# The second expert layer with activations as the stationary operand, in a fused attention and mixture-of-experts block

## The chip, the cores and the metric

The kernel runs on eight cores of one Trainium2 chip. Each core works on one sequence of the batch (512 tokens of 128 values), with all weights for itself; nothing is exchanged between cores. The metric is the device time of the slowest core in microseconds.

## The reference, cut to what matters

```python
x = L0_attn_x                                     # (8, 512, 128)
x = x + attn(layernorm(x))                        # 16 heads of 8, causal, its own residual inside
# the expert layer, on layernorm(x):
gate = x2 @ W_gate                                # (tokens, 8)
kth  = second largest gate of each token
mask = softmax(where(gate >= kth, gate, -inf))    # two experts per token, the others 0
h = relu(x2 @ W1[e] + b1[e])                      # every expert, H = 512
y = h @ W2[e] + b2[e]                             # (tokens, 8, 128)
x = x + (y * mask[..., None]).mean(over experts)
```

All eight experts are computed for all tokens; the mask, divided by 8, weighs their outputs. With the mask of a token written m[e], the last line is x + sum over e of m[e] * (h @ W2[e]) + sum over e of m[e] * b2[e].

## The kernel before

The attention runs in eight stages (two halves of the tokens by four groups of four heads). The expert layer follows and overlaps with the last stage of it. Both expert matrices are split into a rounded high part and a low part of type fp32r (w_hi, w_lo), and so are the layer's inputs (x2_hi, x2_lo) and the hidden values (h_hi, h_lo). Each product is the sum of three matmuls: low by high, high by low, high by high.

The list SUMS (line 58) holds 14 pairs of an expert and a stretch of tokens: experts 0 to 4 on the first half of 256 tokens, the same on the second half, experts 5 and 6 on all 512, expert 7 on each half. The hidden size of 512 is cut into C = 4 chunks of 128, which gives NCH = 56 chunks (line 61), 48 of 256 tokens and 8 of 512. Chunk n = 4m + c is piece c of sum m.

For a chunk, step L1 on TensorE (lines 1110 to 1127) makes the hidden values with features on partitions and tokens as columns, in one of four banks. HID on ScalarE or VectorE adds the bias, applies relu, and writes h_hi (rounded) and hr (full). HL on GpSimd, for one chunk in four on VectorE (line 537), writes h_lo = hr - h_hi. L2 on TensorE (lines 1128 to 1146) takes a 128x128 piece of w2 as the stationary operand and the hidden values of all tokens of the chunk as the moving one, so its sums have model dimensions on partitions and tokens as columns. Four chunks accumulate in one of two sum banks. The ring for hidden values has RING = 12 entries; a HID waits until L2 of the chunk twelve before it is done.

When a sum is done, CB on VectorE (lines 940 to 955) adds the bias b2 (a scalar per partition in this layout) and multiplies by the mask of the expert, then adds into y_sum. As tokens lie along the columns, the mask must stand on all 128 partitions: m_t (8 by 512) is stored to memory and read back broadcast over the partitions by SyncE's queue (lines 571 to 583), into junk for experts 0 and 1 and into unused parts of p for the others. At the end, OT transposes y_sum back to tokens on partitions (lines 1147 to 1150), VectorE adds the residual x1 (line 959), and SyncE stores two halves of 128 KB (line 586).

The order is written out by hand. tensor_plan (line 170) puts slot n of the stage as: placed steps of TENSOR_BY, L2 of chunk n, L1 of chunk n + LAG + 1 = n + 10. TENSOR_BY, SCALAR_BY, VECTOR_BY and POOL_BY (lines 135 to 139) give the slots of the steps for the second half's attention output, norm (X1, XN2, X2T), gate (GT, GE) and mask (MKT). vector_plan puts CB of sum m at its index 4m + 13. Other lines named below: 982 is the warm-up of TensorE, 1032 the matmuls for the row maxima, 1043 part of the step NMT, 1102 the gate matmul GT, 844 the reduction for the maxima.

Of the kernel before, what the change touches and what calls it, by code (L numbers as in the profile page):

```python
# [19 lines left out]
P = 128  # L20
# [114 lines left out]
TENSOR_BY = {("NT", 7): 0, ("AT", 1): 2, ("WO", 1): 3, ("X2T", 1): 8, ("GT", 1): 10, ("MKT", 1): 15}  # L135
SCALAR_BY = {("AT", 1): 11, ("X2T", 1): 17, ("GE", 1): 22, ("MKT", 1): 27}
VECTOR_BY = {("NT", 7): 7, ("X1", 1, 0): 12, ("X1", 1, 1): 12, ("X1", 1, 2): 13, ("X1", 1, 3): 13, ("XN2", 1): 14,
             ("X2L", 1): 17, ("GT", 1): 19, ("GE", 1): 20}
# [5 lines left out]
        "scalar", "scalar", "scalar", "scalar"]  # L144

# [24 lines left out]
def tensor_plan():  # L170

    plan = [("WARM", WARM), ("YT", 0), ("WARM", FILLER), ("KP", 0), ("QP", 0), ("WARM", FILLER)]
    plan += spreads(0) + spreads(1)[:1] + mx(0) + mx(1) + spreads(2)[:1] + mx(2) + spreads(1)[1:] + mx(3)
    plan += [("WARM", 4), ("NMT", 0)] + [step for m in range(HG, HG + LEAD) for step in mx(m)]
    for t, h, scores in slots():
        late = t // G
        before = (t - 1) // G
        parts = [("PV", t - 1, b) for b, at in enumerate(PV_AT[before]) if at == h] if t > 0 else []
        if h == NMT_AT[late] and t < LAST:
            plan.append(("NMT", t + 1))  # L180
        if h == NT_AT[late] and t > 1:
            plan.append(("NT", t - 2))
        if (t, h) == (0, 1):
            plan.append(("YT", 1))
        first = scores[:1] + [("ST", t, h, 0)] if MX_FIRST[late] and t + h > 0 else [("ST", t, h, 0)] + scores[:1]
        plan += first + parts[:1] + scores[1:]
        if late:
            plan.append(("ST", t, h, 1))
        plan += parts[1:] + placed(TENSOR_AT, (t, h))
    plan += [("NT", LAST - 1), ("L1", FILL)] + [("PV", LAST, b) for b in range(4)] + [("L1", n) for n in range(FILL + 1, LAG + 1)]  # L190
    for n in range(NCH):
        plan += placed(TENSOR_BY, n)
        plan.append(("L2", n))
        if n + LAG + 1 < NCH:
            plan.append(("L1", n + LAG + 1))
    plan += [("OT", 0), ("OT", 1)]
    return plan


def scalar_plan():  # L200
# [14 lines left out]
    for n in range(FILL + 1, NCH):  # L215
        plan += placed(SCALAR_BY, n)
        if HID_ON[n] == "scalar":
            plan.append(("HID", n))
        plan += split(W_CHUNKS, len(W_HEADS), n, "scalar")
    return by_heads(plan)  # L220


def vector_plan():
# [20 lines left out]
    plan += [("OT", 0), ("OT", 1)]  # L244
# [22 lines left out]
WORK_STEPS = ("B1T", "YT", "KP", "QP", "VP", "KS", "QS", "NMT", "NT", "AT", "WO", "X2T", "GT", "MKT", "OT")  # L267
# [27 lines left out]
def moe_block_kernel(nc, x, ln_w, ln_b, wqkv, wo, w_gate, w1, b1, w2, b2, out):  # L295
# [5 lines left out]
    masks = nc.dram_tensor("masks", [E, S], F32, kind="Internal").ap()  # L301

    with ExitStack() as ctx:
# [26 lines left out]
        b_s = sb("b_s", [E * C + E, P])  # L330
        b_t = sb("b_t", [P, E * C + E])
# [47 lines left out]
        later_masks = p_rows[:, (RING - 4) * S:(RING - 4 + E - 2) * S].rearrange("p (e s) -> p e s", s=S)  # L379
        mb = [junk[:, e, :] for e in range(2)] + [later_masks[:, e, :] for e in range(E - 2)]  # L380
# [14 lines left out]
        b_loaded = sem("b_loaded")  # L395
        consts_loaded = sem("consts_loaded")
# [49 lines left out]
        masks_stored = sem("masks_stored")  # L446
        masks_loaded = [[sem(f"masks_loaded{half}{part}") for part in range(2)] for half in range(2)]
# [21 lines left out]
        def sum_read(n):  # L469

            n = min(n, len(SUMS) - 1)
            return (y_ready, n + 1) if SUMS[n][0] == 0 else (masked_ready, sum(e > 0 for e, _, _ in SUMS[:n + 1]))
# [8 lines left out]
        def work_read(step):  # L481
# [16 lines left out]
                "MKT": (m_t_ready, n + 1),  # L498
            }[k]
# [43 lines left out]
        def _(sp):  # L543
# [4 lines left out]
            sp.dma_start(b_s[E * C:E * C + E, :], b2).then_inc(b_loaded, 16)  # L548
# [22 lines left out]
            for half in range(2):  # L571

                cols = slice(half * HALF, half * HALF + HALF)
                sp.wait_ge(m_t_ready, half + 1)
                sp.dma_start(masks[:, cols], m_t[:, cols]).then_inc(masks_stored, 16)
                sp.wait_ge(masks_stored, 16 * (half + 1))
                for part, (first, to) in enumerate(((0, junk), (2, later_masks))):
                    if half == 0 and part == 1:

                        sp.wait_ge(o_copied, LAST + 1)  # L580
                    count = 2 if part == 0 else E - 2
                    source = masks[first:first + count, cols].rearrange("(a e) s -> a e s", a=1).broadcast_to([P, count, HALF])
# [4 lines left out]
            sp.wait_ge(out_stored, 32)  # L587
# [69 lines left out]
        def _(act):  # L657
# [3 lines left out]
            def one(step):  # L661
# [7 lines left out]
                elif k == "B1T":  # L669
                    work_full(act, step)  # L670
                    a.activation(b_t[:, :], bank_of(step)[:, 0:E * C + E], copy).then_inc(b_t_ready, 1)
# [69 lines left out]
                elif k == "GE":  # L741
# [3 lines left out]
                    a.activation(gexp[:, tiles, :], gate[:, tiles, :], ACT.Exp).then_inc(gexp_ready, 1)  # L745
                elif k == "MKT":
# [3 lines left out]
                elif k == "HID":  # L750
# [4 lines left out]
                    if n >= RING:  # L755
                        act.wait_ge(l2_done, n - RING + 1)
# [11 lines left out]
        def _(dve):  # L768
            v = nc.vector

            def one(step):
# [153 lines left out]
                elif k == "HID":  # L925
# [4 lines left out]
                    if n >= RING:  # L930
                        dve.wait_ge(l2_done, n - RING + 1)
# [8 lines left out]
                elif k == "CB":  # L940
# [3 lines left out]
                    cols = slice(first, first + tokens)  # L944
                    dve.wait_ge(l2_done, C * n + C)
                    for half in range(first // HALF, (first + tokens) // HALF):
                        dve.wait_ge(masks_loaded[half][0 if e < 2 else 1], 16)
                    whole = y_sum if e == 0 else masked
                    if n > 0:
                        dve.wait_ge(y_ready, n)  # L950
# [5 lines left out]
                elif k == "OT":  # L956
                    half = step[1]
                    work_full(dve, step)
                    v.tensor_tensor(ob[:, 2 * half:2 * half + 2, :], bank_of(step)[:, 0:HALF].rearrange("p (t d) -> p t d", t=2),
                                    x1[:, 2 * half:2 * half + 2, :], ALU.add).then_inc(ob_ready, 1)  # L960
# [5 lines left out]
        def _(pe):  # L966
# [7 lines left out]
            def one(step):  # L974
# [8 lines left out]
                elif k == "B1T":  # L983
                    rows = E * C + E
                    pe.wait_ge(b_loaded, 32)
# [142 lines left out]
                elif k == "L2":  # L1128
                    n = step[1]
                    m, e, c, first, tokens = CHUNKS[n]  # L1130
                    bank = sum_banks[m % 2][:, 0:tokens]
                    if c == 0:
# [54 lines left out]
```

## Time and profile before

| | |
|---|---|
| median of 3 runs | 126.36 us (126.19 to 126.78) |
| the profiled execution, time | 125.36 us |
| its span (slowest core, first to last instruction) | 123.6 us |
| spans of the eight cores | 120.2 to 123.6 us |
| TensorE busy | 110.0 us, 89% |
| VectorE busy | 99.4 us, 80% |
| GpSimd busy | 89.8 us, 73% |
| ScalarE busy | 79.0 us, 64% |

PE is TensorE's matmul, PEld its weight load, which has records of its own. DVE is VectorE, ACT ScalarE, POOL GpSimd, SP SyncE; an engine's name with a q is its queue. Times in the rows are microseconds from the start of the span, unless marked ns. A duration of a matmul is modelled and longer than the distance to the next one; the starts are to be read.

### The profile page before, as it was taken

The page shows a single profiled execution, that of the slowest core. Times are in us where ns is not written, and L with a number is a line of the kernel's source. Part 1 is how long each engine was busy: PE and PEld are TensorE (multiplying, and loading weights), DVE is VectorE, ACT ScalarE, POOL GpSimd, SP SyncE. Part 2 cuts the span into 40 slices and gives each one's busy share as a digit, 9 for nine tenths or more (in the row PEclk, how much of TensorE's full clock was granted, in tenths as well). Part 3 has the DMA queues.
Part 4 walks back from the last instruction along what each step waited for, and adds up shares of the span by engine and source line. Part 5 has one row for each costly group of instructions (what it writes and reads, how often), then busy time and mean ns, then how long its engine had stood idle before and what let it go on. Part 6 is the DMA issues. An engine that isn't in the chain of part 4 may idle for free.

```text
span 123.6 us, 2762 instructions; the slowest of 8 cores (120.2 to 123.6 us)
## 1 busy us (share of the span) xinstructions
PE 110.0 (89%) x847; PEld 91.7 (74%) x847; DVE 99.4 (80%) x299; ACT 79.0 (64%) x186; POOL 89.8 (73%) x115
## 2 busy tenths in 40 slices
PE   4879989999999699999799999889798499999971
PEld 4767779886877457756667889689797488988860
DVE  5596979777999487796887768999991699899981
ACT  2215658866967877687575577795799368976200
POOL 7399939788878566648426825979999599999800
PEclk9999999999999999999999999999999999999998
DMA  2530010134643516150150257000019900000002
GB/s 85 134 129 0 11 35 11 48 102 131 200 123 100 156 38 152 27 166 0 23 152 3 34 104 185 22 0 3 11 33 63 229 14 0 0 5 0 0 0 85
DMA packets 10429, 8.07 MB, mean 65 GB/s; under 512 B 1144, under 2 KB 9392, under 8 KB 10416
## 3 DMA queue, kind: packets, MB, share of 16 engines
q1 hardware_dynamic: 9984, 7.71, 25.3%
q10 hardware_dynamic: 432, 0.20, 0.6%
q8 instruction: 7, 0.11, 0.4%
q14 instruction: 6, 0.05, 0.2%
HBM read 6.84 MB, written 0.28 MB: 58 GB/s over the span
## 4 chain that ended last, share of the span: by engine, by line
PE 65%; DVE 10%; DMA 8%; issue 7%; ACT 6%; SPq 2%; POOL 1%; ACTq 0%
PE pv_ps L1074 8%; PE shared L1032 7%; PE st_ps L1057 6%; PE shared L1125 5%; DMA w_raw<-in_w_dram 5%; PE shared L1127 4%; PE shared L1126 4%; PE pv_ps L1143 3%; PE pv_ps L1146 3%; DMA early<-in_x_dram 3%; PE pv_ps L1144 3%; PE st_ps L1146 2%; PE st_ps L1144 2%; PE st_ps L1143 2%; PE shared L971 2%
## 5 line engine op out<-in xcount | busy, mean ns | idle before, releaser
L844 DVE CUSTOM_DVE_ANT_0 junk<-shared,mask 128x128 f32<-128x128 f32 (+1 forms) x64 | 28.8, 488 | 6.9 <-PE shared L1032 5.1
L719 ACT ACTIVATE p<-st_ps 128x384 f32<-128x384 f32 (+1 forms) x48 | 24.4, 528 | 6.7 <-PE st_ps L1057 6.4
L638 POOL TENSOR_SCALAR_AFFINE_SELECT p<-p 128x256 f32<-128x256 f32 x32 | 13.4, 428 | 12.7 <-ACT p L719 12.6
L644 POOL TENSOR_TENSOR w_lo<-w_raw,w_hi 128x512 fp32r<-128x512 f32 x16 | 20.7, 1295 | 1.8 <-ACT w_hi L731 1.4
L1032 PE MATMUL shared<-kz,q 128*128 128x128 f32 (+1 forms) x64 | 20.4, 369 | 0.7 <-DVE qn L844 0.5
L1057 PE MATMUL st_ps<-q,kz 128*128 128x256 f32 x96 | 19.1, 281 | 0.0
L1057 PEld LDWEIGHTS st_ps<-q,kz 128*128 128x128 f32 x96 | 15.7, 189 | 3.2 <-ACT p L719 1.2
L537 POOL TENSOR_TENSOR kz<-p,kz 128x256 fp32r<-128x256 f32 (+1 forms) x15 | 14.7, 995 | 2.8 <-DVE p L936 2.8
L1125 PE MATMUL shared<-x,w_lo 128*128 128x256 f32 (+1 forms) x44 | 14.0, 318 | 2.1 <-DVE p L936 1.5
L1032 PEld LDWEIGHTS shared<-kz,q 128*128 128x128 f32 x64 | 10.6, 189 | 5.2 <-issue 3.9
L757 ACT ACTIVATE kz<-shared,b_t 128x256 fp32r<-128x256 f32 (+1 forms) x17 | 8.6, 503 | 8.8 <-PE shared L1127 8.8
L1074 PE MATMUL pv_ps<-p,v_op 128*32 128x256 f32 (+1 forms) x192 | 13.0, 354 | 0.4 <-ACT o_sb L726 0.4
L1127 PE MATMUL shared<-x,w_hi 128*128 128x256 f32 (+1 forms) x44 | 13.0, 295 | 0.0
L1126 PE MATMUL shared<-x,w_hi 128*128 128x256 f32 (+1 forms) x44 | 13.0, 294 | 0.0
L537 POOL TENSOR_TENSOR kq<-p,q 128x256 fp32r<-128x256 f32 (+1 forms) x12 | 11.2, 954 | 1.7 <-DVE p L936 1.7
L537 POOL TENSOR_TENSOR kz<-early,kz 128x256 fp32r<-128x256 f32 x15 | 12.3, 841 | 0.0
L1125 PEld LDWEIGHTS shared<-x,w_lo 128*128 128x128 f32 x44 | 8.3, 188 | 3.6 <-DVE p L936 2.3
L955 DVE TENSOR_TENSOR attn<-attn,o_sb 128x256 f32<-128x256 f32 (+1 forms) x12 | 8.7, 727 | 0.4
L761 ACT ACTIVATE p<-shared,b_t 128x256 f32<-128x256 f32 (+1 forms) x17 | 9.0, 531 | 0.0
L1126 PEld LDWEIGHTS shared<-x,w_hi 128*128 128x128 f32 x44 | 8.3, 189 | 0.2
L982 PE MATMUL st_ps<-ident 128*128 128x128 f32 x34 | 7.0, 377 | 1.6 <-POOL ident L598 1.6
L1127 PEld LDWEIGHTS shared<-x,w_hi 128*128 128x128 f32 x44 | 8.3, 188 | 0.2
(143 smaller groups left out, 303.3 us busy)
## 6 DMA issues: line engine op xcount, KB each, us to landing
w_raw<-in_w_dram SPq DMA_DIRECT2D x8, 512.0 KB, 4.5
p<-masks SPq DMA_DIRECT2D x2, 768.0 KB, 9.1
kz<-x SPq DMA_DIRECT2D x24, 32.0 KB, 1.9
junk<-masks SPq DMA_DIRECT2D x2, 256.0 KB, 6.5
early<-in_x_dram SPq DMA_DIRECT2D x2, 128.0 KB, 3.2
out_dram<-xr SPq DMA_DIRECT2D x2, 128.0 KB, 1.9
wqkv_s<-in_wqkv_dram ACTq DMA_DIRECT2D x1, 192.0 KB, 3.1
wo_s<-in_wo_dram SPq DMA_DIRECT2D x1, 64.0 KB, 3.4
```

The source lines that it names most:

```text
L537: engine.tensor_tensor(h_lo[n % RING][:, 0:tokens], hr[n % RING][:, 0:tokens], h_hi[n % RING][:, 0:tokens].bitcast(F32), ALU.subtract).the ...
L638: g.affine_select(out=v, in_=v, compare_op=ALU.is_ge, fill=0.0, base=0, pattern=[[0, 2], [1, P]], channel_multiplier=-1).then_inc(p_masked, 1)
L644: g.tensor_tensor(w_lo[:, n, part], w_raw[:, at % WRAW, part], w_hi[:, n, part].bitcast(F32), ALU.subtract).then_inc(w_lo_ready, 1)
L719: a.activation(p[:, s % 2, h, 4 * u:4 * u + w // P, :].rearrange("p b q -> p (b q)"), st_ps[:, n % 2, 0:w], ACT.Exp, scale=scale).then_inc ...
L761: a.activation(hr[n % RING][:, 0:tokens], l1_banks[L1_BANK[n]][:, 0:tokens], ACT.Relu, bias=b_t[:, e * C + c:e * C + c + 1]).then_inc(hidd ...
L844: last = v.tensor_tensor_reduce(out=junk[:, n % 2, at:at + w], in0=bank_of(step)[:, at:at + w], in1=mask[:, S - w:S], op0=ALU.add, op1=ALU ...
L1032: last = t.matmul(bank_of(step)[:, at:at + w], q1[:, g, i * P:(i + 1) * P], kz[:, g, h, 0:w], start=True, stop=True)
L1057: last = t.matmul(st_ps[:, n % 2, at:at + tiles * P], kz[:, g, h, j * P:(j + 1) * P], q2[:, s % 2, first:first + tiles * P], start=True, s ...
L1074: last = t.matmul(pv_ps[R * h:R * h + R, s % 2, first:first + tiles * P], v_op[:, j, HG * g + h, :], p[:, s % 2, h, 4 * u + at // P:4 * u ...
L1125: t.matmul(bank, w1_of(w_lo, e, c), x2_hi[:, cols], start=True, stop=False)
L1126: t.matmul(bank, w1_of(w_hi, e, c), x2_lo[:, cols], start=False, stop=False)
L1127: t.matmul(bank, w1_of(w_hi, e, c), x2_hi[:, cols], start=False, stop=True).then_inc(l1_filled, 1)
```

## The change

L2 is turned round: a 128x128 tile of hidden values (128 tokens) is the stationary operand, and the 128x128 piece of w2 is the moving one. A chunk of 256 tokens takes two such units, one of 512 takes four, each of three matmuls of 128 columns. Sums have tokens on partitions. The order inside a sum is by tile, then by chunk c; slot n of the plan holds two units (four for the sums of 512 tokens). CB becomes one operation per tile: x1 = sum * m_tok[e] + x1, with the mask as a scalar per partition taken from m_tok. The bias part is a small matmul BM of m_t by b2 for each half, added into x1 by VectorE. The masks' way through memory, y_sum, masked, the transposes OT and the buffer ob are gone. The output is stored straight from x1, in three transfers: tiles 0 and 1, and tile 2, by SyncE, tile 3 by ScalarE. b2 is loaded into its own buffer instead of into rows of b_s. The waits on the ring follow the new order (l2_ended).

```diff
-TENSOR_BY = {..., ("MKT", 1): 15}
+TENSOR_BY = {..., ("MKT", 1): 15, ("BM", 0): 24, ("BM", 1): 30}
-             ("X2L", 1): 17, ("GT", 1): 19, ("GE", 1): 20}
+             ("X2L", 1): 17, ("GT", 1): 19, ("GE", 1): 20, ("BM", 0): 38, ("BM", 1): 44}
...
+def tiles_of(first, tokens):
+    return range(first // P, (first + tokens) // P)
...
     for n in range(NCH):
         plan += placed(TENSOR_BY, n)
-        plan.append(("L2", n))
+        m, part = divmod(n, C)
+        tiles = tiles_of(*SUMS[m][1:])
+        units = [("L2", m, i, c) for i in tiles for c in range(C)]
+        plan += units[part * len(tiles):part * len(tiles) + len(tiles)]
         if n + LAG + 1 < NCH:
             plan.append(("L1", n + LAG + 1))
-    plan += [("OT", 0), ("OT", 1)]
...
+        def l2_count(m, i, c):
+            e, first, tokens = SUMS[m]
+            return C * (sum(len(tiles_of(*before[1:])) for before in SUMS[:m]) + i - first // P) + c + 1
+
+        def l2_ended(n):
+            m, c = divmod(n, C)
+            return l2_count(m, tiles_of(*SUMS[m][1:])[-1], c)
...
-            for half in range(2):
-                cols = slice(half * HALF, half * HALF + HALF)
-                sp.wait_ge(m_t_ready, half + 1)
-                sp.dma_start(masks[:, cols], m_t[:, cols]).then_inc(masks_stored, 16)
-                sp.wait_ge(masks_stored, 16 * (half + 1))
...
-                    sp.dma_start(to[:, :, cols], source).then_inc(masks_loaded[half][part], 16)
-            for half in range(2):
-                sp.wait_ge(ob_ready, half + 1)
-                sp.dma_start(out_t[:, 2 * half:2 * half + 2, :], ob[:, 2 * half:2 * half + 2, :]).then_inc(out_stored, 16)
+            for tiles in ((0, 1), (2,)):
+                sp.wait_ge(acc_ready, acc_last(tiles))
+                sp.dma_start(out_t[:, tiles[0]:tiles[-1] + 1, :], x1[:, tiles[0]:tiles[-1] + 1, :]).then_inc(out_stored, 16)
...
+                elif k == "STORE":
+                    act.wait_ge(acc_ready, acc_last((3,)))
+                    act.dma_start(out_t[:, 3, :], x1[:, 3, :]).then_inc(out_stored, 16)
...
-                        act.wait_ge(l2_done, n - RING + 1)
+                        act.wait_ge(l2_done, l2_ended(n - RING))
...
-                    v.scalar_tensor_tensor(out=whole[:, cols], in0=sum_banks[n % 2][:, 0:tokens], scalar=b_t[:, E * C + e:E * C + e + 1],
-                                           in1=mb[e][:, cols], op0=ALU.add, op1=ALU.mult).then_inc(y_ready if e == 0 else masked_ready, 1)
-                    if e > 0:
-                        dve.wait_ge(*sum_read(n))
-                        v.tensor_tensor(y_sum[:, cols], y_sum[:, cols], masked[:, cols], ALU.add).then_inc(y_ready, 1)
+                    dve.wait_ge(l2_done, l2_count(n, tiles_of(first, tokens)[-1], C - 1))
+                    for i in tiles_of(first, tokens):
+                        if acc_before(step, (i,)) > 0:
+                            dve.wait_ge(acc_ready, acc_before(step, (i,)))
+                        v.scalar_tensor_tensor(out=x1[:, i, :], in0=sum_banks[n % 2][:, i * P - first:i * P - first + P],
+                                               scalar=m_tok[:, i, e:e + 1], in1=x1[:, i, :], op0=ALU.mult, op1=ALU.add).then_inc(acc_ready, 1)
...
-                    h, l = h_hi[n % RING][:, 0:tokens], h_lo[n % RING][:, 0:tokens]
-                    t.matmul(bank, w2_of(w_lo, e, c), h, start=(c == 0), stop=False)
-                    t.matmul(bank, w2_of(w_hi, e, c), h, start=False, stop=False)
+                    t.matmul(bank, h_hi[n % RING][:, cols], w2_of(w_lo, e, c), start=(c == 0), stop=False)
+                    t.matmul(bank, h_hi[n % RING][:, cols], w2_of(w_hi, e, c), start=False, stop=False)
                     pe.wait_ge(*lo_done(n))
-                    t.matmul(bank, w2_of(w_hi, e, c), l, start=False, stop=(c == C - 1)).then_inc(l2_done, 1)
+                    t.matmul(bank, h_lo[n % RING][:, cols], w2_of(w_hi, e, c), start=False, stop=(c == C - 1)).then_inc(l2_done, 1)
...
+                elif k == "BM":
+                    half = step[1]
+                    pe.wait_ge(m_t_ready, half + 1)
+                    pe.wait_ge(b2_loaded, 16)
+                    for i in range(2):
+                        at = half * HALF + i * P
+                        last = t.matmul(bank[:, i * P:(i + 1) * P], m_t[:, at:at + P], b2_s[:, :], start=True, stop=True)
+                    last.then_inc(work_filled, 1)
```

## Rows read from the trace of the kernel before

**Rows 1.** The page, part 1: engine, busy us, share of the span, instructions.
```profile
PE 110.0 (89%) x847; PEld 91.7 (74%) x847; DVE 99.4 (80%) x299; ACT 79.0 (64%) x186; POOL 89.8 (73%) x115
```

**Rows 2.** Busy time by stretch: length, engines' busy us (instructions), clock, DMA share, GB/s.
```profile
97.40:119.00 21.60, 21.60 (x137) 19.52 (x138) 20.72 (x32) 12.92 (x26) 18.52 (x17) 1.00 0.07 21
12.00:24.00 12.00, 11.16 (x84) 10.14 (x88) 10.45 (x58) 8.80 (x24) 9.24 (x12) 1.00 0.09 24
```

**Rows 3.** Timeline of TensorE's matmuls: start, duration, line, out<-in, stationary, moving.
```profile
70.42 0.36 PE L1143 MATMUL st_ps<-kz,w_lo 128*128 128x256 f32 x1
...
74.61 0.28 PE L1143 MATMUL pv_ps<-kz,w_lo 128*128 128x256 f32 x1
...
77.22 0.28 PE L1127 MATMUL st_ps<-x,w_hi 128*128 128x256 f32 x1
...
108.71 0.39 PE L1143 MATMUL st_ps<-kz,w_lo 128*128 128x512 f32 x1
...
109.41 0.28 PE L1125 MATMUL shared<-x,w_lo 128*128 128x256 f32 x1
...
116.36 0.28 PE L1143 MATMUL st_ps<-kz,w_lo 128*128 128x256 f32 x1
...
119.07 0.28 PE L1146 MATMUL pv_ps<-kz,w_hi 128*128 128x256 f32 x1
```

**Rows 4.** TensorE's waits after 70 us: in total, times, longest.
```profile
PE pv_ps L1143 <- DVE attn L951: 2.0, 1, 2.0
PE shared L1125 <- DVE p L936: 1.5, 3, 0.7
...
PE shared L971 <- DVE xr L888: 0.4, 1, 0.4
```

**Rows 5.** Timeline of VectorE, the combine of the second half's first sum.
```profile
96.84 0.48 DVE L951 SCALAR_TENSOR_TENSOR attn<-pv_ps,b_t,junk 128x256 f32<-128x256 f32 x1 [3.54 <-issue]
```

**Rows 6.** DMA issues, the masks of experts 2 to 7: KB each, us to landing.
```profile
p<-masks SPq DMA_DIRECT2D x2, 768.0 KB, 9.1
```

**Rows 7.** Timeline of weight loads beside short matmuls; several in a row are one line.
```profile
59.08 0.52 PEld L1102 LDWEIGHTS shared<-wg_s,x_t 128*128 128x128 f32 x4 [0.54 <-issue]
...
14.29 0.98 PEld L982 LDWEIGHTS st_ps<-ident 128*128 128x128 f32 x8
...
41.79 0.31 PEld L1043 LDWEIGHTS shared<-ident_r,qn 128*128 128x128 f32 x2
```

**Rows 8.** Timeline of weight loads, two matmuls of one chunk on one piece of w_hi.
```profile
94.87 0.19 PEld L1126 LDWEIGHTS st_ps<-x,w_hi 128*128 128x128 f32 x1
94.99 0.19 PEld L1127 LDWEIGHTS st_ps<-x,w_hi 128*128 128x128 f32 x1
```

**Rows 9.** VectorE's groups by form: busy us, mean ns, idle before.
```profile
L951 DVE SCALAR_TENSOR_TENSOR o_sb<-pv_ps,b_t,p 128x256 f32<-128x256 f32 x4 | 1.9, 474 | 0.3 <-PE pv_ps L1146 0.3
...
L955 DVE TENSOR_TENSOR attn<-attn,o_sb 128x256 f32<-128x256 f32 x10 | 6.9, 694 | 0.3
...
L844 DVE CUSTOM_DVE_ANT_0 junk<-shared,mask 128x128 f32<-128x128 f32 x16 | 4.6, 290 | 2.4 <-PE shared L1043 1.2 <-PE shared L1032 0.7 <-issue 0.2
```

**Rows 10.** Timeline of the tail on VectorE; the span ends at 123.6 us.
```profile
119.39 0.48 DVE L951 SCALAR_TENSOR_TENSOR o_sb<-pv_ps,b_t,p 128x256 f32<-128x256 f32 x1 [0.27 <-PE pv_ps L1146]
...
120.93 0.42 DVE L959 TENSOR_TENSOR xr<-shared,x 128x256 f32<-128x256 f32 x1 [0.26 <-PE shared L971]
```

**Rows 11.** Timeline of short matmuls, in narrow windows that part merged ones.
```profile
41.91 0.23 PE L1043 MATMUL shared<-ident_r,qn 128*128 128x128 f32 x1
...
41.97 0.27 PE L1043 MATMUL shared<-ident_r,qn 128*128 128x128 f32 x1
...
12.07 0.33 PE L1032 MATMUL shared<-kz,q 128*128 128x128 f32 x1 [0.23 <-ACT q L704]
...
12.24 0.39 PE L1032 MATMUL shared<-kz,q 128*128 128x256 f32 x2
```

**Rows 12.** Timeline of weight loads, the first warm-up.
```profile
1.57 3.92 PEld L982 LDWEIGHTS st_ps<-ident 128*128 128x128 f32 x18 [1.57 <-POOL ident L598]
```

More of the change, by code:

```diff
@@ L265, with acc_before, acc_last, acc_after @@
 PE_PLAN = tensor_plan()
-WORK_STEPS = ("B1T", "YT", "KP", "QP", "VP", "KS", "QS", "NMT", "NT", "AT", "WO", "X2T", "GT", "MKT", "OT")
+ACC_OPS = []
+for _step in vector_plan():
+    if _step[0] == "CB":
+        ACC_OPS += [(_step, (i,)) for i in tiles_of(*SUMS[_step[1]][1:])]
+    elif _step[0] == "BM":
+        ACC_OPS.append((_step, tuple(tiles_of(_step[1] * HALF, HALF))))
+def acc_before(step, tiles):
+    at = ACC_OPS.index((step, tiles))
+    return max([n + 1 for n in range(at) if set(ACC_OPS[n][1]) & set(tiles)], default=0)
+def acc_last(tiles):
+    return max(n + 1 for n, op in enumerate(ACC_OPS) if set(op[1]) & set(tiles))
+def acc_after(step):
+    return max(n + 1 for n, op in enumerate(ACC_OPS) if op[0] == step)
+WORK_STEPS = ("B1T", "YT", "KP", "QP", "VP", "KS", "QS", "NMT", "NT", "AT", "WO", "X2T", "GT", "MKT", "BM")
 WORK_AT = {s: n for n, s in enumerate(s for s in PE_PLAN if s[0] in WORK_STEPS)}
@@ L329, in moe_block_kernel @@
         wg_s = sb("wg_s", [P, E])
-        b_s = sb("b_s", [E * C + E, P])
-        b_t = sb("b_t", [P, E * C + E])
+        b_s = sb("b_s", [E * C, P])
+        b_t = sb("b_t", [P, E * C])
+        b2_s = sb("b2_s", [E, D])
         w_raw = sb("w_raw", [P, WRAW, 2 * H])
@@ L445, in moe_block_kernel @@
         m_t_ready = sem("m_t_ready")
-        masks_stored = sem("masks_stored")
-        masks_loaded = [[sem(f"masks_loaded{half}{part}") for part in range(2)] for half in range(2)]
         w_hi_ready = {engine: sem(f"w_hi_ready_{engine}") for engine in ("scalar", "vector")}
@@ L469, in sum_read @@
         def sum_read(n):
-            n = min(n, len(SUMS) - 1)
-            return (y_ready, n + 1) if SUMS[n][0] == 0 else (masked_ready, sum(e > 0 for e, _, _ in SUMS[:n + 1]))
+            return acc_ready, acc_after(("CB", n))
         def bank_of(step):
@@ L498, in work_read @@
                 "MKT": (m_t_ready, n + 1),
+                "BM": (acc_ready, acc_after(step)) if k == "BM" else None,
             }[k]
@@ L570, in _ @@
                                  w2_t[:, e:e + 2, :, :]).then_inc(w_loaded[n], 16)
-            for half in range(2):
-                cols = slice(half * HALF, half * HALF + HALF)
-                sp.wait_ge(m_t_ready, half + 1)
-                sp.dma_start(masks[:, cols], m_t[:, cols]).then_inc(masks_stored, 16)
-                sp.wait_ge(masks_stored, 16 * (half + 1))
[L577 to L582, printed above, removed]
-                    sp.dma_start(to[:, :, cols], source).then_inc(masks_loaded[half][part], 16)
-            for half in range(2):
-                sp.wait_ge(ob_ready, half + 1)
-                sp.dma_start(out_t[:, 2 * half:2 * half + 2, :], ob[:, 2 * half:2 * half + 2, :]).then_inc(out_stored, 16)
-            sp.wait_ge(out_stored, 32)
+            for tiles in ((0, 1), (2,)):
+                sp.wait_ge(acc_ready, acc_last(tiles))
+                sp.dma_start(out_t[:, tiles[0]:tiles[-1] + 1, :], x1[:, tiles[0]:tiles[-1] + 1, :]).then_inc(out_stored, 16)
+            sp.wait_ge(out_stored, 48)
         @block.gpsimd
@@ L670, in one @@
                     work_full(act, step)
-                    a.activation(b_t[:, :], bank_of(step)[:, 0:E * C + E], copy).then_inc(b_t_ready, 1)
+                    a.activation(b_t[:, :], bank_of(step)[:, 0:E * C], copy).then_inc(b_t_ready, 1)
                 elif k == "YT":
@@ L943, in one @@
                     e, first, tokens = SUMS[n]
[L944 to L950, printed above, removed]
-                    v.scalar_tensor_tensor(out=whole[:, cols], in0=sum_banks[n % 2][:, 0:tokens], scalar=b_t[:, E * C + e:E * C + e + 1],
-                                           in1=mb[e][:, cols], op0=ALU.add, op1=ALU.mult).then_inc(y_ready if e == 0 else masked_ready, 1)
-                    if e > 0:
-                        dve.wait_ge(*sum_read(n))
-                        v.tensor_tensor(y_sum[:, cols], y_sum[:, cols], masked[:, cols], ALU.add).then_inc(y_ready, 1)
-                elif k == "OT":
+                    dve.wait_ge(l2_done, l2_count(n, tiles_of(first, tokens)[-1], C - 1))
[5 more added lines that the diff above has]
+                elif k == "BM":
                     half = step[1]
                     work_full(dve, step)
-                    v.tensor_tensor(ob[:, 2 * half:2 * half + 2, :], bank_of(step)[:, 0:HALF].rearrange("p (t d) -> p t d", t=2),
-                                    x1[:, 2 * half:2 * half + 2, :], ALU.add).then_inc(ob_ready, 1)
+                    tiles = slice(2 * half, 2 * half + 2)
+                    if acc_before(step, tuple(tiles_of(half * HALF, HALF))) > 0:
+                        dve.wait_ge(acc_ready, acc_before(step, tuple(tiles_of(half * HALF, HALF))))
+                    v.tensor_tensor(x1[:, tiles, :], bank_of(step)[:, 0:HALF].rearrange("p (t d) -> p t d", t=2), x1[:, tiles, :],
+                                    ALU.add).then_inc(acc_ready, 1)
             for step in vector_plan():
@@ L983, in one @@
                 elif k == "B1T":
-                    rows = E * C + E
-                    pe.wait_ge(b_loaded, 32)
+                    rows = E * C
+                    pe.wait_ge(b_loaded, 16)
                     t.transpose(bank[:, 0:rows], b_s[:, :], ident[0:rows, 0:rows]).then_inc(work_filled, 1)
@@ L1128, in one @@
                 elif k == "L2":
[L1129 to L1132, printed above, removed]
+                    m, i, c = step[1:]
+                    n = C * m + c
+                    e, first, tokens = SUMS[m]
+                    cols = slice(i * P - first, i * P - first + P)
+                    bank = sum_banks[m % 2][:, cols]
+                    if c == 0 and i == first // P:
                         if m == 0:
```

25 lines of the change are left out of this document (8 added, 17 removed).

## The prediction, made blind

> **What bounds the kernel now.** I read the page's busy shares first: TensorE is at 89% of the span [rows 1]. That is an average, so the second reading is the busy time by stretch: from 97.4 to 119.0 us TensorE is busy in all 21.60 us, VectorE in 20.72, GpSimd in 18.52, at a granted clock of 1.00, that is 2.4 GHz [rows 2]. The change touches this expert stage, and there TensorE is the longest engine, with the others close behind. The third reading is TensorE's timeline, by the distance between starts, since ends are modelled. The second layer's first matmul starts at 70.42, its last at 119.07: 48.65 us [rows 3]. The fourth is who TensorE waited for in that stretch: 2.0 us for the combine, 1.5 us in three waits for VectorE's copies of hidden values, 0.4 us for the second normalisation [rows 4]. The profile counts idle time from a modelled end; a matmul lasts 0.28 there where the next starts 0.11 later, so each of the five costs 0.17 more: 3.9 + 0.85 = 4.7 us. Real work is 48.65 - 4.7 = 43.9 us. The largest wait has a cause that the change removes: VectorE sat 3.54 us before the first combine of the second half [rows 5], which needs a mask that comes through memory, and such a mask transfer takes 9.1 us to landing [rows 6].
>
> **What a matmul costs here.** Each 128x256 matmul starts 0.1135 us after the last (74.61 to 77.22, 23 steps) to 0.118 us (116.36 to 119.07, 23 steps), a 128x512 one 0.233 (108.71 to 109.41, three) [rows 3]. The layer has 48 chunks of 256 tokens and 8 of 512, with three matmuls each: 144 x 0.116 + 24 x 0.233 = 22.3 us.
>
> **What it costs turned round.** The tokens become the stationary side, in tiles of 128: a chunk of 256 tokens is two units, one of 512 is four. 48 x 2 + 8 x 4 = 128 units of three matmuls, 384 in all, each moving 128 columns. The number of columns stays the same (384 x 128 = 144 x 256 + 24 x 512), and a sum by columns sees no change. But each matmul has a weight load, and these grow from 168 to 384. What does a 128x128 load cost where the matmul beside it is too short to hide it? The gate matmuls move 8 columns only, and four loads take 0.52 us of which the last lasts 0.19: (0.52 - 0.19) / 3 = 0.11 from load to load. Eight loads for 128 columns each in the warm-up after 14 us give (0.98 - 0.19) / 7 = 0.113. Two of line 1043, whose operands have the expert layer's type (fp32r), give 0.31 - 0.19 = 0.12 [rows 7]. The load sets the pace, and it costs what a 256-column matmul happens to take: the old form hid it exactly, the new one can't. 384 x 0.116 = 44.5 us (43.6 to 45.3 with the two ends above): **22.2 us more on TensorE**. That two of the three share the stationary h_hi saves no load: lines 1126 and 1127 use the same piece of w_hi one after the other now, and the trace has a load for each, 0.12 apart [rows 8].
>
> **Other parts on TensorE.** The bias matmuls (BM) are two steps of two tiles, each tile two instructions if it goes as the gate step does (four for two tiles): 8 x 0.113 = 0.9 us. The OT transposes lie in the tail. Semaphore waits: a unit has the three that a chunk had, in the same 0.35 us, so nothing; if the sequencer can't keep up, this cover is gone. The five waits of [rows 4] are for engines that get more time: a slot of the stage (two units and an L1) takes 6 x 0.116 + 0.35 = 1.04 us instead of 0.69, with the same work or less for the others, so I let them all go, and with them 1.0 us of slow restarts and short gaps behind them. The new order needs chunk 4m+3 in slot 4m+1, two slots sooner, and frees chunk 4m two slots later. L1 runs ten chunks ahead, and the ring entry of chunk 4m comes free in slot 4m+2, just before L1 of chunk 4m+12 goes out. GpSimd, which makes three of four low parts, was busy 18.52 of 21.60 us and gets half as long again. It keeps up. What stays is 0 to 1.5 us.
>
> **VectorE and the masks.** The combines and their adds are 12 x 0.474 and 10 x 0.694 us in the short form, with the wide forms some 16 us together [rows 9]. They become 32 combines of 128x128 with a scalar per partition, and two adds. No such row exists. The nearest below is the 128x128 reduction out of the same memory, 0.290; the nearest above the 128x256 combine, 0.474 [rows 9]. So 9 to 15 us; I take 0.29, as it is the same size. The gain of 1 to 7 us lies wholly beside TensorE: VectorE would have under 50 us of work in a stretch of 66. If TensorE's loads were hidden, this would count. The masks' six transfers leave SyncE's queue, and only the stores stood behind them. A combine now waits for slot 4m+3 ahead of a low part of VectorE that is due eight slots later. The bias row that had its own transfer has it still, into another buffer.
>
> **Tail.** Before, from the last start, 119.07, over combine, add, transposes, and the add that ends at 121.35, to 123.6: 4.53 us [rows 10]. After: 0.32 to the first combine, 0.55 for two, then the store, 123.6 - 121.35 = 2.25, of half the size and on ScalarE's queue (0.5 either way). 3.1 us, 1.4 less.
>
> **The sum**, for the profiled execution: 70.42 + 43.9 - 22.3 + 44.5 + 0.9 - 1.0 = 136.4 for the last start, + 3.1 = **139.5 us of span** against 123.6. Its own time was 125.36, so 1.8 lies outside the span: 141.3. The median of the runs shown, 126.36, stands 1.0 above it. I carry that over: **142.3 us**.
>
> **The rivals.**
> The load stays hidden (faster). In line 1043 the second matmul starts 0.06 us after the first, 41.97 after 41.91 [rows 11]. If all followed at 0.06, the layer costs 23.0 us, the mask wait (2.2) and 1.4 of tail are gained against 0.7 and 0.9: 126.4 - 2.0 = 124.4. It turns at a pitch of (22.3 + 2.7) / 384 = 0.065. Against it: four loads for 8 columns still stand 0.11 apart [rows 7]. 3%.
> The pair on h_hi shares a load: 256 x 0.116 = 29.7 us instead of 44.5, so 127.5 us, still slower. [rows 8] speak against it. 5%, with other ways to a cheaper load. The Trainium skill (TensorE: Matmul & The Clock Gate, "Back-to-back issue gap") has a stream of load and matmul pairs with 128 columns at about 81 ns each. By it the layer costs an estimated 31.1 us, and the kernel takes 129. No row here has two such loads 81 ns apart.
> Load and matmul in series: in the first stage a matmul of 128 columns is followed after 0.17 us, 12.07 and 12.24 [rows 11]. 384 x 0.17 = 65.3 us, so 163. Against it: the series of [rows 7], which have the same load and matmul sizes. 3%.
> The clock falls: with half the columns per us TensorE may be granted 1.2 GHz. The first warm-up had 18 loads in 3.92 us, 0.211 each, where the same instruction later took 0.113 [rows 12]. Only the last ten slots have no L1 between: 24 units, 72 x (0.211 - 0.116) = 6.8 us, 149 us. Against it: from 12 to 24 us TensorE ran 84 mostly short matmuls at a granted 1.00 [rows 2]. 6%.
>
> **How the numbers follow.** The forecast's case has 80%: 142.3, with 0.9 either way for the pitch, up to 1.5 for remaining waits, 0.5 for the store and 1.0 for the offset, so 139.5 to 146.5, which is the range, since it leaves out under 2 in 10. Another 3% is for something not seen. From no change about 0.5% can be told. Slower by more has 96% (the shared load is slower too), faster 3%, same 1%.
>
> **What would show it.** Right: second-layer matmuls 0.113 to 0.118 apart, one load for each; TensorE's waits after 70 us under 1.5 us together; the layer from about 70.4 to 136.4; VectorE and GpSimd idle for TensorE's sake; combines near 0.29 us. Wrong: starts 0.06 or 0.08 apart, fewer loads than matmuls, a granted clock under 1.00 near the end, or TensorE waiting for low parts or ring entries.

## The result, and the profile after

| | before | after |
|---|---|---|
| median of four runs each | 126.28 us (124.88 to 126.78) | 141.38 us (139.85 to 152.41) |
| ratio of the undisturbed runs | | 1.117, 95% interval 1.103 to 1.130 |
| the profiled execution, its span | 125.36, 123.6 | 140.65, 138.9 |
| TensorE busy | 110.0 us (89%) | 129.6 us (93%) |
| VectorE busy | 99.4 us (80%) | 90.3 us (65%) |
| weight loads | 847 | 1067 |

(The ratio leaves out disturbed runs, 152.41, in which the cores of one die were granted a clock of 0.87 to 0.91, and 142.12 and 126.78, which are over 1.5% above the fastest run of their kernel, and so compares means of 140.5 and 125.8 us.) The forecast was 142.3 us, 139.5 to 146.5. The first part of the page of the kernel after answers to [rows 1]:

```profile
PE 129.6 (93%) x1067; PEld 113.6 (82%) x1067; DVE 90.3 (65%) x305; ACT 80.5 (58%) x186; POOL 86.4 (62%) x115
```

TensorE has 220 matmuls more: 216 in the second layer (384 instead of 168), 8 for the bias, 4 transposes less. Each has its load. By stretch (length, busy us of TensorE, its loads, VectorE, ScalarE, GpSimd, then the granted clock), against [rows 2]:

```profile
70.40:98.00 27.60, 27.60 (x242) 27.30 (x241) 17.83 (x52) 19.08 (x48) 19.81 (x25) 1.00 0.01 2
98.00:115.00 17.00, 17.00 (x126) 15.82 (x127) 8.11 (x18) 10.67 (x21) 9.99 (x10) 1.00 0.01 2
115.00:127.00 12.00, 12.00 (x105) 11.86 (x105) 5.63 (x13) 5.58 (x14) 5.49 (x6) 1.00 0.00 0
127.00:136.50 9.50, 9.23 (x83) 9.09 (x82) 2.84 (x9) 0.43 (x2) 1.46 (x2) 1.00 0.05 16
```

TensorE never pauses in the stage, at a granted clock of 1.00. VectorE is busy for 34.4 us of these 66.1, against 20.72 of 21.60 before. The answer for TensorE's waits after 70 us is empty; the 2.0, 1.5 and 0.4 us of [rows 4] are gone. VectorE waits now, for the sums and for the first layer:

```profile
DVE x L972 <- PE pv_ps L1169: 6.8, 5, 2.1
DVE kz L956 <- PE shared L1149: 5.9, 6, 2.1
DVE x L972 <- PE st_ps L1169: 5.5, 5, 2.1
```

The timeline of TensorE's matmuls, slot with two units and an L1, and the last start, against [rows 3]:

```profile
95.08 0.23 PE L1166 MATMUL pv_ps<-w_lo,q 128*128 128x128 f32 x1
95.14 0.28 PE L1167 MATMUL pv_ps<-w_hi,q 128*128 128x128 f32 x1
95.25 0.27 PE L1169 MATMUL pv_ps<-w_hi,kq 128*128 128x128 f32 x1
95.36 0.27 PE L1166 MATMUL pv_ps<-w_lo,q 128*128 128x128 f32 x1
95.47 0.28 PE L1167 MATMUL pv_ps<-w_hi,q 128*128 128x128 f32 x1
95.59 0.27 PE L1169 MATMUL pv_ps<-w_hi,kq 128*128 128x128 f32 x1
95.70 0.33 PE L1147 MATMUL shared<-x,w_lo 128*128 128x256 f32 x1
95.87 0.28 PE L1148 MATMUL shared<-x,w_hi 128*128 128x256 f32 x1
...
96.10 0.23 PE L1166 MATMUL pv_ps<-w_lo,q 128*128 128x128 f32 x1
...
135.96 0.28 PE L1169 MATMUL pv_ps<-w_hi,kz 128*128 128x128 f32 x1
```

The starts of 128-column matmuls stand 0.11 us apart, with 0.06 only from the first behind a 256-column one to the second (95.08 to 95.14); the step from 95.70 to 95.87, where a 256-column one follows, gives those 0.05 back. The slot takes 96.10 - 95.08 = 1.02 us. The loads themselves (on this core, near the end, no L1 between):

```profile
128.64 0.19 PEld L1166 LDWEIGHTS pv_ps<-w_lo,q 128*128 128x128 f32 x1
128.75 0.19 PEld L1167 LDWEIGHTS pv_ps<-w_hi,q 128*128 128x128 f32 x1
...
129.20 0.19 PEld L1169 LDWEIGHTS pv_ps<-w_hi,kq 128*128 128x128 f32 x1
```

Five steps in 0.56 us are 0.112 each, and the two on h_hi (lines 1166 and 1167) have a load each.

### The profile page after: what moved, and what is told of

It is laid out like the page before. It is cut to its first block, busy times and chain, and to the rows that moved or that the text cites. A ratio compares the mean times of both kernels' runs of the same rounds, so it can differ in the third digit from the quotient of the medians.

```text
span 138.9 us, 3273 instructions; the slowest of 8 cores (136.3 to 138.9 us)
## 1 busy us (share of the span) xinstructions
PE 129.6 (93%) x1067; PEld 113.6 (82%) x1067; DVE 90.3 (65%) x305; ACT 80.5 (58%) x186; POOL 86.4 (62%) x115
## 4 chain that ended last, share of the span: by engine, by line
PE 79%; DMA 6%; ACT 5%; SPq 3%; issue 3%; DVE 2%; POOL 1%; DVEq 0%; ACTq 0%
PE pv_ps L1096 7%; PE shared L1054 6%; PE shared L1147 6%; PE pv_ps L1167 5%; PE st_ps L1167 5%; PE st_ps L1169 5%; PE pv_ps L1169 5%; PE st_ps L1079 5%; PE st_ps L1166 4%; PE pv_ps L1166 4%; PE shared L1149 4%; PE shared L1148 4%; DMA w_raw<-in_w_dram 4%; SPq L595 3%; DMA early<-in_x_dram 2%
## 5 line engine op out<-in xcount | busy, mean ns | idle before, releaser
L665 POOL TENSOR_TENSOR w_lo<-w_raw,w_hi 128x512 fp32r<-128x512 f32 x16 | 20.7, 1293 | 2.2 <-ACT w_hi L752 1.9
L571 POOL TENSOR_TENSOR kz<-p,kz 128x256 fp32r<-128x256 f32 (+1 forms) x15 | 13.3, 892 | 10.8 <-DVE p L960 3.8
L1147 PE MATMUL shared<-x,w_lo 128*128 128x256 f32 (+1 forms) x44 | 15.3, 347 | 0.5 <-issue 0.5
L571 POOL TENSOR_TENSOR kq<-p,q 128x256 fp32r<-128x256 f32 (+1 forms) x12 | 10.3, 870 | 5.3 <-ACT p L785 3.6
L571 POOL TENSOR_TENSOR kz<-early,kz 128x256 fp32r<-128x256 f32 x15 | 11.1, 752 | 3.7 <-DVE early L960 1.3
L1167 PE MATMUL st_ps<-w_hi,kz 128*128 128x128 f32 x48 | 13.2, 275 | 0.0
L1169 PE MATMUL st_ps<-w_hi,kz 128*128 128x128 f32 x48 | 13.2, 275 | 0.0
L1166 PE MATMUL st_ps<-w_lo,kz 128*128 128x128 f32 x48 | 12.7, 265 | 0.0
L956 DVE TENSOR_SCALAR kz<-shared,b_t 128x256 fp32r<-128x256 f32 (+1 forms) x15 | 7.5, 497 | 6.8 <-PE shared L1149 6.7
L1167 PE MATMUL pv_ps<-w_hi,kz 128*128 128x128 f32 x40 | 11.0, 275 | 0.0
L1169 PE MATMUL pv_ps<-w_hi,kz 128*128 128x128 f32 x40 | 11.0, 274 | 0.0
```

The source lines that it names most:

```text
L665: g.tensor_tensor(w_lo[:, n, part], w_raw[:, at % WRAW, part], w_hi[:, n, part].bitcast(F32), ALU.subtract).then_inc(w_lo_ready, 1)
L1147: t.matmul(bank, w1_of(w_lo, e, c), x2_hi[:, cols], start=True, stop=False)
L1166: t.matmul(bank, h_hi[n % RING][:, cols], w2_of(w_lo, e, c), start=(c == 0), stop=False)
L1167: t.matmul(bank, h_hi[n % RING][:, cols], w2_of(w_hi, e, c), start=False, stop=False)
L1169: t.matmul(bank, h_lo[n % RING][:, cols], w2_of(w_hi, e, c), start=False, stop=(c == C - 1)).then_inc(l2_done, 1)
```

## The experiments

The theory: on TensorE each 128x128 load of this type (fp32r) costs 0.111 to 0.116 us, up to 256 columns hide behind it, and nothing else of the change matters for the time. Rivals: the orientation or the new order costs; the columns cost; a floor per instruction or the semaphore waits cost; and, on the other side, what the removed mask path was worth.

**The old kernel with short matmuls.** Orientation, order, masks and tail are those of before, only the matmuls are cut.

```diff
-                    t.matmul(bank, w2_of(w_lo, e, c), h, start=(c == 0), stop=False)
-                    t.matmul(bank, w2_of(w_hi, e, c), h, start=False, stop=False)
+                    def in_tiles(w, x, whole=False, **flags):
+                        for i in range(0, tokens, tokens if whole else P):
+                            cut = slice(i, i + (tokens if whole else P))
+                            last = t.matmul(bank[:, cut], w2_of(w, e, c), x[:, cut], **flags)
+                        return last
+                    in_tiles(w_lo, h, c == 0, start=(c == 0), stop=False)
+                    in_tiles(w_hi, h, start=False, stop=False)
                     pe.wait_ge(*lo_done(n))
-                    t.matmul(bank, w2_of(w_hi, e, c), l, start=False, stop=(c == C - 1)).then_inc(l2_done, 1)
+                    in_tiles(w_hi, l, c == C - 1, start=False, stop=(c == C - 1)).then_inc(l2_done, 1)
```

> The kernel before, with its layout, its order, its masks and its tail, only the second-layer matmuls cut into pieces of 128 tokens, each with its own load of the same w2 piece (348 matmuls instead of 168; the first and the last of each sum stay whole). Load theory (each 128x128 load costs 0.111 to 0.116 us on TensorE, and up to 256 columns hide behind it): the layer costs 320 x 0.111 + 24 x 0.116 + 4 x 0.233 = 39.3 us instead of 22.3, and the 5 us or so of TensorE's waits and gaps vanish, so about 11 to 13 us more than before, 137 to 139. Rival, orientation (the cost lies in hidden values as the stationary side, in the new order or in the new combines): within 1 us of before, 126. Rival, columns: the same number of columns, so 126.

Measured: 137.93 us (137.73 to 138.73), ratio to before 1.099 (1.091 to 1.107). That is 12.4 us over before (138.1 against 125.6, the means behind the ratio) with no other part of the change made, and with 348 loads where the changed kernel has 384. In its timeline of loads, merged ones stand as x2 and x4; (0.53 - 0.19) / 3 = 0.113:

```profile
100.10 0.31 PEld L1146 LDWEIGHTS pv_ps<-kz,w_lo 128*128 128x128 f32 x2
100.33 0.53 PEld L1146 LDWEIGHTS pv_ps<-kz,w_hi 128*128 128x128 f32 x4
```

The columns fall as a cause, and the orientation and the new order fall as causes of these 12.4 us. Four matmuls here have the same stationary piece in a row and load it four times.

**Fewer columns moved, the same loads.** Each second-layer matmul of the changed kernel moves 64 columns:

```diff
-                    t.matmul(bank, h_hi[n % RING][:, cols], w2_of(w_lo, e, c), start=(c == 0), stop=False)
+                    t.matmul(bank[:, 0:P // 2], h_hi[n % RING][:, cols], w2_of(w_lo, e, c)[:, 0:P // 2], start=(c == 0), stop=False)
```

(and so for the other two, and the combine.)

> The changed kernel, with only 64 of the 128 columns of w2 moved in each second-layer matmul and half the combine's width: half of the model dimensions don't get the experts' outputs. The loads stay 384 of 128x128. Load theory: nothing changes, 140 to 141 us as the changed kernel, pitch 0.111. Rival, columns (128 columns of this type take 0.11): pitch near 0.06 and 120 to 125 us.

Measured: 172.38 us (two runs). The expectation of 140 to 141 missed, and so did the rival's 120 to 125: the clock fell. Busy time by stretch on core 2, whose clock fell between 98 and 100 us, then on core 5, which kept it until after 130 us and ended at 142.2:

```profile
80.00:90.00 10.00, 10.00 (x90) 9.96 (x89) 6.66 (x23) 7.04 (x19) 7.61 (x10) 1.00 0.01 2
90.00:100.00 10.00, 10.00 (x84) 9.74 (x84) 3.76 (x11) 7.14 (x18) 7.04 (x9) 0.98 0.01 2
100.00:110.00 10.00, 10.00 (x47) 9.55 (x46) 2.98 (x8) 2.80 (x7) 4.71 (x6) 0.50 0.00 0
```

```profile
100.00:110.00 10.00, 10.00 (x75) 9.17 (x74) 4.25 (x11) 6.33 (x12) 5.61 (x8) 1.00 0.00 0
```

No wait of TensorE for another engine stands in the stage on either core: it counts as busy in all of 10.00 us on both, with 47 matmuls at a granted 0.50 (1.2 GHz) and 75 at 1.00 (2.4 GHz). The loads on core 5 at full clock, and then on core 2 at half:

```profile
100.43 0.19 PEld L1169 LDWEIGHTS st_ps<-w_hi,kz 128*128 128x128 f32 x1
100.54 0.19 PEld L1166 LDWEIGHTS st_ps<-w_lo,kz 128*128 128x128 f32 x1
100.65 0.19 PEld L1167 LDWEIGHTS st_ps<-w_hi,kz 128*128 128x128 f32 x1
```

```profile
100.36 0.33 PEld L1166 LDWEIGHTS st_ps<-w_lo,kz 128*128 128x128 f32 x1
100.57 0.33 PEld L1167 LDWEIGHTS st_ps<-w_hi,kz 128*128 128x128 f32 x1
100.79 0.33 PEld L1169 LDWEIGHTS st_ps<-w_hi,kz 128*128 128x128 f32 x1
```

At 1.00 the pitch is 0.11 with 64 columns as with 128, so it isn't the columns. At 0.50 it is 0.215. The time shows the clock, the pitch shows the load. What brings the clock down is not shown by this pair of cores, which run the same instructions.

**Between the two: 96 columns.** The same edit with 3 * P // 4.

> The changed kernel with 96 of the 128 columns of w2 moved, a quarter of the model dimensions without the experts' outputs. The run with 64 columns kept the load's pitch (0.112 us at full clock) but lost the clock after about 98 us. Load theory, if TensorE keeps its clock: no change, 140 to 141 us, pitch 0.111. If the clock falls again, later and for less time: 145 to 170 us, with the pitch still 0.111 wherever 1.00 is granted and about 0.21 where 0.50 is. Rival, columns: pitch 0.085, 130 us.

Measured: 146.67 us in one run, beside 127.07 for the runs of before taken with it; spans of 138.2 to 144.9. It is the second branch of the expectation. Core 7, the slowest, by stretch:

```profile
125.00:130.00 5.00, 5.00 (x47) 5.00 (x46) 1.42 (x5) 2.51 (x6) 1.42 (x3) 1.00 0.01 3
130.00:135.00 5.00, 5.00 (x41) 5.00 (x40) 1.87 (x6) 0.00 (x0) 0.84 (x2) 0.83 0.00 0
135.00:145.00 10.00, 7.30 (x35) 7.14 (x34) 1.08 (x4) 0.00 (x0) 0.00 (x0) 0.50 0.09 26
```

Up to 130 us it runs like the kernel with 128 columns, and a load still starts each 0.11 us at 132.53 and 132.64 on this core. The clock falls in the last slots, where no L1 lies between; from 130 to 135 us the eight cores have 0.55 to 0.83. So fewer columns for the same TensorE time brought nothing, and in these three runs went with a lost clock.

**A smaller load.** The stationary side is cut to 64 tokens, the 128 columns stay, and so do the number of matmuls and every wait.

```diff
+                    half_cols = slice(i * P - first, i * P - first + P // 2)
...
-                    t.matmul(bank, h_hi[n % RING][:, cols], w2_of(w_lo, e, c), start=(c == 0), stop=False)
+                    t.matmul(bank[0:P // 2, :], h_hi[n % RING][:, half_cols], w2_of(w_lo, e, c), start=(c == 0), stop=False)
```

(and so for the other two; the combine works on 64 partitions.)

> The changed kernel, with only the first 64 tokens of each tile as the stationary side, 128 columns moved as before: half of the tokens don't get the experts' outputs. The same 384 matmuls, the same waits, loads of 64 columns. Load theory, with a load's time by its columns: pitch about 0.06, 384 x 0.05 = 19 us less on TensorE, of which VectorE's and GpSimd's work leaves some 15 to 18, so 123 to 126 us. Rival, a floor per matmul (sequencer, semaphore waits) of 0.11, or a load that costs the same at any size: no change, 140 to 141.

Measured: 125.36 us (one run), beside 126.16 for before and 140.65 for the profiled run of the changed kernel. Its loads, then its matmuls:

```profile
100.40 0.14 PEld L1170 LDWEIGHTS pv_ps<-w_hi,kz 128*64 128x64 f32 x1
100.46 0.13 PEld L1167 LDWEIGHTS pv_ps<-w_lo,kz 128*64 128x64 f32 x1
100.52 0.14 PEld L1168 LDWEIGHTS pv_ps<-w_hi,kz 128*64 128x64 f32 x1
```

```profile
100.46 0.22 PE L1170 MATMUL pv_ps<-w_hi,kz 128*64 128x128 f32 x1
100.52 0.23 PE L1167 MATMUL pv_ps<-w_lo,kz 128*64 128x128 f32 x1
```

0.06 us from start to start, with as many instructions and semaphore waits. That takes the floor per instruction out, and the waits: the pitch follows the width of the stationary side. Fifteen microseconds go with half of each load. That it isn't 19 lies less with the other engines, as the expectation had it, since TensorE's waits after 70 us are 0.7 us together. A slot with an L1 takes 0.77 us (90.33 to 91.10) instead of 1.02, so 0.25 less, where six loads alone would give 0.31.

**One load for two products.** w_lo and w_hi lie in one buffer and are moved together, 256 columns into two neighbouring parts of the sum bank; the combine takes both parts. Experts 5 and 6 are split into halves of the tokens for this.

```diff
-                    t.matmul(bank, h_hi[n % RING][:, cols], w2_of(w_lo, e, c), start=(c == 0), stop=False)
-                    t.matmul(bank, h_hi[n % RING][:, cols], w2_of(w_hi, e, c), start=False, stop=False)
+                    at = (e % 2) * H + c * P
+                    t.matmul(sum_banks[m % 2][:, both], h_hi[n % RING][:, cols], w_two[:, :, E // 2 + e // 2, at:at + P],
+                             start=(c == 0), stop=False)
                     pe.wait_ge(*lo_done(n))
-                    t.matmul(bank, h_lo[n % RING][:, cols], w2_of(w_hi, e, c), start=False, stop=(c == C - 1)).then_inc(l2_done, 1)
+                    t.matmul(sum_banks[m % 2][:, both.start + P:both.stop], h_lo[n % RING][:, cols], w2_of(w_hi, e, c),
+                             start=False, stop=(c == C - 1)).then_inc(l2_done, 1)
```

> The changed kernel with one load of h_hi for both of its products: w_lo and w_hi pieces are moved together as 256 columns into two neighbouring parts of the sum bank, h_lo by w_hi goes to the second part, and the combine takes both parts, one after the other. All sums are of 256 tokens. Loads 256 instead of 384. Load theory: 128 x 0.111 = 14.2 us less, 126.4; with VectorE's 32 further combines of 0.345 (11 us) in a stretch that shrinks to 51 us, up to 2 more: 126 to 129. Rival, columns: no change, 140. It would also tell whether the new layout can reach the old kernel's 126.3.

Measured: 128.60 us (128.06 to 129.26), ratio to before 1.025 (1.015 to 1.034), so some 12 us under the changed kernel (128.34 against 140.65 in the profiled runs). A third fewer loads, the same columns. TensorE has no wait in the stage here either. A slot of four loads and an L1 in its timeline of matmuls:

```profile
100.34 0.34 PE L1148 MATMUL st_ps<-x,w_two 128*128 128x256 f32 x1
...
100.75 0.28 PE L1168 MATMUL st_ps<-w_two,q 128*128 128x256 f32 x1
100.87 0.22 PE L1171 MATMUL st_ps<-w_two,kq 128*128 128x128 f32 x1
100.93 0.33 PE L1168 MATMUL st_ps<-w_two,q 128*128 128x256 f32 x1
101.10 0.22 PE L1171 MATMUL st_ps<-w_two,kq 128*128 128x128 f32 x1
101.16 0.33 PE L1148 MATMUL shared<-x,w_two 128*128 128x256 f32 x1
```

101.16 - 100.34 = 0.82 us for seven loads, 0.117 each, not 0.111. Over 256 loads that is 1.5 us, an estimate that covers most of the 1.9 us between 126.4 and the profiled run's 128.34. The layout still doesn't reach the old kernel, since one product in three (h_lo) has a load that is only half covered.

**What the masks' wait was worth.** Three edits of the kernel before. First, ScalarE's copy of the mask earlier, so that the way through memory begins earlier:

```diff
-SCALAR_BY = {("AT", 1): 11, ("X2T", 1): 17, ("GE", 1): 22, ("MKT", 1): 27}
+SCALAR_BY = {("AT", 1): 11, ("X2T", 1): 17, ("GE", 1): 22, ("MKT", 1): 25}
```

> The kernel before, with ScalarE's copy of the second half's transposed mask (MKT) two chunks earlier in its order, so that the masks' way through memory starts about 2 us earlier. If the wait of 3.5 us of VectorE, and of 2.0 us of TensorE, costs the whole kernel what it shows: 1 to 2 us less, 124.5 to 125.3. Rival, the wait is cover for GpSimd and VectorE, which are nearly full around it: under 0.5 us.

Measured: ratio 0.986 (0.979 to 0.993) to before; the median of all eight runs is 125.06 us against 125.87. The load of the first masks of the second half is issued at 86.61, and VectorE's first combine with them runs 3.1 us earlier than in [rows 5], after 1.4 us of idle time instead of 3.5, and that for TensorE's sum and no longer for the mask. SyncE's queue, then VectorE's timeline:

```profile
86.61 0.36 SPq L583 DMA_DIRECT2D junk<-masks  x1
```

```profile
93.74 0.48 DVE L951 SCALAR_TENSOR_TENSOR attn<-pv_ps,b_t,junk 128x256 f32<-128x256 f32 x1 [1.36 <-PE st_ps L1146]
```

Second, no wait for them at all, as the second half takes the first half's masks:

```diff
-                    for half in range(first // HALF, (first + tokens) // HALF):
+                    mcols = slice(0, tokens) if tokens == HALF else cols
+                    for half in range(0, tokens // HALF):
```

(and the combine reads mb[e][:, mcols].)

> The kernel before, in which the sums of the second half of the tokens take the masks of the first half (experts 0 to 4 and 7), so their combines needn't wait for the second half's masks; the transfers still run. The weighting of the second half is so another one, the work is the same. If the masks' wait costs what TensorE's waits show: 2 us less, 124.3. Rival, GpSimd, busy in all of 90 to 96 us, sets the pace right after: 0 to 1 us less.

Measured: 0.989 (0.982 to 0.996), median 124.12 us. Both are 1.4 to 1.8 us of 126, and their intervals overlap: the wait is worth about what TensorE's 2.0 us in [rows 4] say, a little less. And the copy earlier still:

> The kernel before with ScalarE's MKT at index 24 instead of 27 (25 gave a ratio of 0.986 to before). TensorE's transpose stands only shortly before, so ScalarE may wait about 0.2 us for it, which its own idle time covers. Theory, the mask's way through memory is what VectorE waited for, and 25 took nearly all of the wait: the same as 25 within 0.5%, ratio 0.98 to 0.99. Rival, a part of the wait was left at 25: ratio 0.97 to 0.98. If ScalarE's wait matters: 0.99 to 1.00.

Measured: 0.984 (0.979 to 0.990), median 125.31 us against 127.07 for the runs of before taken with it, the same as at 25 within the intervals. In the traces of all three TensorE's wait of 2.0 us for the combine is gone, while its waits for VectorE's copies are 1.6 to 1.9 us instead of 1.5. The two kernels with the earlier copy compute all that the kernel before does, and they beat both it, by 1.4 and 1.6%, and the changed one.

## Why the prediction came out

By its own steps:

- *The load sets the pace, 384 x 0.116 = 44.5 us.* The mechanism is shown from both sides: halving the load halves the pitch (0.06) and gives back 15 us; cutting the old matmuls alone costs 12.4 us. The size was too high: the pitch of pure 128-column matmuls is 0.112, so 43.0 us. I had taken the value from 256-column matmuls and not from the short ones of [rows 7], which say 0.11, 0.113 and 0.12. That is 1.5 us.
- *The shared stationary saves nothing.* Held: a load for each, in both kernels.
- *The bias matmuls, 0.9 us.* Mis-sized. The timeline of TensorE around the first of them, matmuls and then loads:

```profile
97.01 0.28 PE L1149 MATMUL st_ps<-x,w_hi 128*128 128x256 f32 x1
97.22 0.71 PE L1176 MATMUL shared<-b_s,m_t 8*128 8x128 f32 x4
97.86 0.33 PE L1166 MATMUL st_ps<-w_lo,kz 128*128 128x128 f32 x1
```

```profile
96.90 0.19 PEld L1149 LDWEIGHTS st_ps<-x,w_hi 128*128 128x128 f32 x1
97.22 0.52 PEld L1176 LDWEIGHTS shared<-b_s,m_t 8*128 8x128 f32 x4
97.86 0.19 PEld L1166 LDWEIGHTS st_ps<-w_lo,kz 128*128 128x128 f32 x1
```

  From 97.12, where the next matmul was due, to 97.86 are 0.74 us, 1.5 for both instead of 0.9. The four loads themselves stand 0.11 apart, (0.52 - 0.19) / 3, as taken. The rest lies at their two ends: the first starts 0.32 us after the load before it, and 0.31 us pass from the fourth (97.55) to the next, where 0.11 is the rule, and the second bias pair does the same (103.88, 104.21, 104.84). Why is not shown.
- *All of TensorE's waits go, up to 1.5 us stay.* None stayed, and the 1.0 us of restarts went too. The layer ran from 70.90 to 135.96, 65.06 us against 66.0 forecast: 1.5 less for the pitch and 0.6 more for the bias give 65.1. It began 0.48 us later than the 70.42 that the sum starts from, a shift that the sum did not have.
- *VectorE lies beside TensorE.* Held: 34.4 us of work in 66.1. The combine's price was too low, 0.345 us (0.29 taken, 0.29 to 0.47 as bounds), which costs nothing.

```profile
L972 DVE SCALAR_TENSOR_TENSOR x<-pv_ps,m_tok,x 128x128 f32<-128x128 f32 x16 | 4.8, 345 | 6.8 <-PE pv_ps L1169 6.8
```

- *Tail 3.1 us.* 138.9 - 135.96 = 2.94 us, against 4.53 before [rows 10].
- *The offset.* 1.75 us outside the span, as before; the median lies 0.7 above the profiled run and not 1.0, and that is partly luck, as it stands on 142.12, while the mean behind the ratio, 140.5, is below the profiled run.

So the mechanism held, and the forecast of 142.3 for 141.38 has errors of either sign in it. Ratio to ratio it said 1.126 (142.3 by 126.36), and 1.117 was measured.

Of the rivals, *the load stays hidden* and *the pair shares a load* fell with the pitch and the count of loads. The figure of about 81 ns that the Trainium skill has (TensorE: Matmul & The Clock Gate, "Back-to-back issue gap") would have given an estimated 31.1 us for the layer; the runs have 0.11 us per pair for this type, in three kernels, and the measurement decides. *In series* fell too: a step near 0.17 us stands only where a matmul of other work comes in, as to the first 256-column one of an L1 (95.70 to 95.87) or behind the bias pair (97.86 to 98.02). *The clock falls* didn't happen in the profiled run of 128 columns, but my argument against it was weak: it rested on a stretch of 12 us with a mixed load [rows 2], and at 96 and 64 columns the clock did fall, at 96 in just the last slots that I had named, and at 64, on core 2, from about 99 us on. Where it fell, the pitch of 0.211 from [rows 12] was the right price (0.215).

What the faster rival had gathered on its side was real: 1.4 to 1.8 us for the masks' wait, 1.6 for the tail. That is 3 us against 20.7 of loads.

## What to carry to other kernels

Before turning a matmul round, count weight loads, not columns: with 128x128 stationary tiles of this 32-bit type a load took 0.11 us, as long as 256 moving columns took, so the matmuls of 64, 96 and 128 columns paid for a load that they couldn't hide. If a product must be turned, put more columns behind each load (two halves of a split weight side by side brought back some 12 us of 15), and look first for the plain fix of the stall that the turn was to remove: here an engine's copy two steps earlier in its order gave 1.4%.

## What the runs showed of the hardware that was not expected

- TensorE's granted clock fell from 1.00 to 0.50 while TensorE had no wait on record. With 64 moving columns a matmul it was busy in all of 10.00 us in each stretch, and seven of eight cores ended with a mean clock of 0.79 to 0.80 in the profiled run, four in the other; with 96 columns the clock fell only in the last slots, down to 0.50 on the slowest core; with 128 columns it stayed at 0.99 to 1.00 on all eight cores of the profiled run up to 136 us. The times are 172.4 and 146.7 us for less work than 141.4. Which property of the shorter matmuls the clock follows was not tested.
- A load's time goes by the width of the stationary side: 0.112 us for 128 columns with 64, 96 or 128 columns moved, and 0.06 for 64 columns with 128 moved.
- At a granted 0.50 the load's pitch is nearly twice as long: 0.215 us against 0.112.
